# Causal attention inside a long fused network: the four value products of a head group in one block at the group's end, its maxima turned and split at its beginning

**Trace summary.** The page is one execution under the profiler, slowest core; times in us unless marked ns, Lnnn a source line. Parts: engine busy times, 40 slices in busy tenths (PEclk is TensorE's granted clock), DMA queues, the critical chain, the costliest instruction groups (busy, mean ns, idle before and its releaser), DMA issues. The chain is left out here.

```text
span 2401.0 us, 44539 instructions
## 1 busy us (share of the span) xinstructions
PE 2084.7 (87%) x15328; PEld 1612.0 (67%) x15328; DVE 1642.8 (68%) x3066; ACT 1280.1 (53%) x2221; POOL 711.1 (30%) x688
## 2 busy tenths in 40 slices
PE   5969777999986899869998567999985499999998
PEld 4758633555555788769998223454454399999998
DVE  2867756787835776636665697777735777777775
ACT  2434443666653444235554233666642088888885
POOL 1423200232310000037886001222310145555553
PEclk8989888999998899979999787999987799999999
DMA  3000024221203000086565343122104367777774
GB/s 124 1 0 0 0 80 111 55 57 51 58 1 111 1 1 1 22 200 103 116 98 66 103 109 79 52 58 50 50 1 129 123 202 223 221 223 221 220 223 96
DMA packets 176772, 218.55 MB, mean 91 GB/s; under 512 B 34057, under 2 KB 152498, under 8 KB 176242
## 3 DMA queue, kind: packets, MB, share of 16 engines
q1 hardware_dynamic: 146290, 175.19, 23.8%
q0 software_dynamic: 30336, 41.44, 10.6%
HBM read 161.25 MB, written 54.79 MB: 90 GB/s over the span
## 5 line engine op out<-in xcount | busy, mean ns | idle before, releaser
L1414 ACT ACTIVATE L_attn_probs<-L_attn_ps_t 128x512 f32<-128x512 f32 x640 | 370.2, 599 | 233.6 <-PE L_attn_ps_t L1332 228.5
L1314 PE MATMUL L_attn_ps_m<-L_attn_k,L_attn_q 96*128 96x512 bf16 (+3 forms) x1024 | 277.5, 312 | 35.0 <-DMA L_attn_k<-L_k_parts 29.3
L1279 POOL TENSOR_SCALAR_AFFINE_SELECT L_attn_probs<-L_attn_probs 128x512 f32<-128x512 f32 x256 | 153.3, 635 | 452.9 <-ACT L_attn_probs L1414 452.9
L1332 PE MATMUL L_attn_ps_t<-L_attn_q,L_attn_k 98*128 98x512 bf16 (+3 forms) x1024 | 245.7, 301 | 3.4 <-ACT L_attn_probs L1414 3.1
L1314 PEld LDWEIGHTS L_attn_ps_m<-L_attn_k,L_attn_q 96*128 96x128 bf16 x1024 | 102.2, 100 | 205.1 <-issue 156.2
L2462 POOL DMA_INDIRECT out<-L_experts_result,L_moe_give x78 | 161.3, 2068 | 208.5 <-DVE L_experts_result L2634 196.6
L1455 DVE TENSOR_REDUCE L_attn_top<-L_attn_ps_m 128x2 f32<-128x1024 f32 x128 | 156.6, 1223 | 73.7 <-PE L_attn_ps_m L1316 71.5
L1316 PE MATMUL L_attn_ps_m<-L_attn_causal,L_attn_ident 128*128 128x128 bf16 x1024 | 198.4, 225 | 0.0
L1356 PE MATMUL L_attn_ps_v<-L_attn_probs,L_attn_v 128*32 128x512 f32 (+3 forms) x2048 | 193.5, 453 | 3.6 <-POOL L_attn_probs L1279 3.0
L2741 POOL DMA_INDIRECT L_experts_token<-L_moe_rows,L_moe_take x80 | 81.6, 1019 | 377.4 <-POOLq L1778 325.2
L2480 PE MATMUL L_experts_ps_y<-L_experts_w_high,L_experts_hT_low 128*128 128x256 f32 x624 | 179.6, 288 | 0.0
(11 more groups left out here) (435 smaller groups left out, 6042.8 us busy)
## 6 DMA issues: line engine op xcount, KB each, us to landing
L_staged_w<-L_ffn_w SPq DMA_DIRECT2D x78, 1024.0 KB, 7.7
L_attn_q<-L_q_parts SPq DMA_DIRECT2D x64, 192.0 KB
L_attn_q<-L_q_parts SPq DMA_DIRECT2D x64, 128.0 KB
L_moe_rows<-L_moe_ln_normed SPq DMA_DIRECT2D x16, 512.0 KB, 3.0
L_q_parts<-L_qkv_q_parts SPq DMA_DIRECT2D x32, 192.0 KB, 2.9
L_q_parts<-L_qkv_parts SPq DMA_DIRECT2D x32, 192.0 KB, 3.1
load_ring<-x SPq DMA_DIRECT2D x8, 512.0 KB, 4.0
L_attn_q<-L_q_parts SPq DMA_DIRECT2D x64, 64.0 KB
```

The source lines that it names most:

```text
L1279: return pool.affine_select(out=block, in_=block, compare_op=ALU.is_ge, fill=0.0, base=0, pattern=columns, channel_multiplier=-1)
L1314: pe.matmul(bank[:, at:at + width], q[j][0:96, head, qb * P:(qb + 1) * P], k[j][0:96, 0:width], start=True, stop=False)
L1332: last = pe.matmul(bank[:, at:at + width], k[j][0:98, kb * P:(kb + 1) * P], q[j][0:98, head, kb * P:S], start=True, stop=True)
L1414: act.activation(probs[j % 2][:, place[unit], :], ps_t[:, n % 2, :], ACT.Exp, scale=scale).then_inc(exped, 1)
```

**Timings so far.**

| what | value |
|---|---|
| median of 3 runs | 2397.37 us (2393.83 to 2398.58) |
| the profiled execution's own time | 2402.66 us |
| span of its profile | 2401.0 us |
| TensorE busy over the span | 2084.7 us (87%) |
| VectorE busy | 1642.8 us (68%) |
| ScalarE busy | 1280.1 us (53%) |
| GpSimd busy | 711.1 us (30%) |
| attention of layer 2 | from about 390 to 700 us of the span |
| attention of layer 3 | from about 1465 to 1770 us of the span |

**Reference program.**

```python
q = rotate(x @ Wq.T)          # 16 heads of 16, tokens in 8 sequences of 512
k, v = rotate(x @ Wk.T), x @ Wv.T        # 4 key/value heads, each for 4 query heads
scores = einsum('bqhd,bkhd->bhqk', q, k) / 4
p = softmax(where(key <= query, scores, -inf), axis=-1)
out = einsum('bhqk,bkhd->bqhd', p, v) * (g_slc + g_swa)[..., None]
return out.reshape(B, S, 256) @ Wo.T
```

**Modification.** The three positions behind steps 4, 6 and 8 are given up: all four key blocks of the value products stand behind step 9. The maxima of the next group are turned before step 0, and split before the first reduction. Normalising stands behind the third reduction of a turn. Nothing is added or left out, no semaphore count changes, and ScalarE, GpSimd and SyncE keep their order. The loop over the turns in the kernel has the same shape.

```diff
@@ attention
-    TOPS_AT, TURN_AT, WEIGH_AT = 2, 5, (4, 6, 8, 9)
+    TURN_AT, WEIGH_AT = 5, {9: (0, 1, 2, 3)}
@@ tensor: unit
+                    if tops:
+                        turn_tops(u + 1, (j + 1) % 4, first_tops)
                     for n in range(UN):
                         if maxima:
                             max_bank(u + 2, (j + 2) % 4, n // 2, n % 2, False)
                         exp_unit(u, j, n, first)
-                        if n == TOPS_AT and tops:
-                            turn_tops(u + 1, (j + 1) % 4, first_tops)
                         if n == TURN_AT and turn:
                             turn_out(u - 2, (j + 2) % 4, tops)
                         if n in WEIGH_AT and weigh:
-                            weigh_values(u - 1, (j + 3) % 4, WEIGH_AT.index(n), first_weigh)
+                            for kb in WEIGH_AT[n]:
+                                weigh_values(u - 1, (j + 3) % 4, kb, first_weigh)
@@ vector: unit
+                    if tops:
+                        split_tops(u + 1, (j + 1) % 4, first_tops)
                     for n in range(SW):
                         if maxima:
                             reduce(u + 2, (j + 2) % 4, n, False)
-                        if n == 1 and tops:
-                            split_tops(u + 1, (j + 1) % 4, first_tops)
-                        if n == 3 and turn:
+                        if n == 2 and turn:
                             normalise(u - 2, first_norm)
```

**Estimate beforehand.** Attention was taken as bound by TensorE's own list, which does not always stream. Saving 0.60 us a turn in layer 2 and 0.78 in layer 3 over 29 turns gives 40.0 us: 2397.4 to 2357 us, range 2345 to 2380.

**Effect.** The edit saved 1.5% of the run time.

The changed kernel took 2362.3 us in the median of 4 runs (2356.8 to 2363.1), against 2397.0 of the kernel before (4 runs): a ratio of 0.9852, 95% interval 0.9834 to 0.9870. In five further rounds it took 2358.9 us against 2400.6, a ratio of 0.9820 (0.9805 to 0.9836). So it is 35 to 42 us faster; 2357 us was predicted.

The account below looks back on a forecast made before the run.

Parts of the forecast that it names:

- the first case: Whole kernel: the gain comes as summed, 2346 to 2367 us; chance 0.70.
- Four changes a turn at 0.25 us each: TensorE, value products before the change: entering the strips costs 0.10 us, leaving 0.15, in all 1.00 of 9.09 us.
- No cost between adjacent key blocks: TensorE, gathered value products: boundaries between key blocks cost 0 (bounds 0.00 and 0.25 us), so the block takes 2.28 us.
- The second rival: Key-block boundaries not free at full clock: three show 0.13 us of loads each, giving 2380 us; chance 0.12.
- VectorE's walk: VectorE's operations through the new turn: done at 7.8 us in layer 2, 8.1 in layer 3; TensorE asks about 8.5.
- The new wait of 0.15 us: TensorE at the third sweep's first half bank waits for the first reduction: 0.15 us a turn, bounds 0 and 0.38.
- The turn: New attention turn in either layer: 5.96 + 0.10 + 2.28 + 0.15 = 8.49 us.
- The edges at nothing: Starts and ends of both layers: no net effect, plus or minus 4 us; starts cost some 1 to 2 us.
- The clock: TensorE's granted clock in the steady stretch of the changed kernel: expected to stay at 1.00.
- the fifth rival: TensorE's clock falls to 1.2 GHz in the value-product block: 2481 us every turn, 2419 every second turn; chance 0.07.

Follow-up runs that it names:

- norm_only: Kernel before with only the normalisation moved, from behind a turn's fourth reduction to behind its third; 2396.1 us, ratio 0.9988 to the kernel before.
- after_norm_late: Changed kernel, but normalising stands behind the fourth reduction of a turn, as before the change; 2359.3 us, ratio 0.9830 to the kernel before.
- tops_in_block: Changed kernel, but the next group's maxima are turned between the third and fourth key blocks (turns 1 to 29); 2374.2 us, 0.9894 to the kernel before.

**Why the prediction was right.**

The forecast was the first case, 2346 to 2367 us, and both medians of the changed kernel lie in it. By its steps:

- *Four changes a turn at 0.25 us each.* Right. The experiment that adds one measured 0.24 us.
- *No cost between adjacent key blocks.* Right, though it had been seen at half clock only: the loads are spaced by 0.32 us for 768 columns at 2.4 GHz, and the block took 2.30 us where 2.28 stood in the sum. The second rival, 0.13 us of loads at each boundary, did not occur. The Trainium skill's page "TensorE: Matmul & The Clock Gate", section "Part 3: Packing small matmuls — row/col tiling", says that a load overlaps a running matmul only where the row groups differ; the trace does not agree, since the loads (0.13 us) lie within the 0.32 us of a pass. The same section also lets a load be pulled ahead when it targets the background weight buffer, which the prediction left out; whether that is at work here no run shows.
- *VectorE's walk.* Right to 0.1 us at every point. Counted from L1341 at 505.25, the first reduction started at 1.08 (1.10 in the text), the third at 3.47 (1.10 + 1.14 + 1.21 = 3.45), the normalisation at 4.61 (4.6), and the last result was there at 7.76 (7.8). The spare 0.7 us in layer 2 was as stated, and 0.4 in layer 3, where the last reduction ended at 1605.99 and L1341 came at 1606.36.
- *The new wait of 0.15 us.* The weight loads stood idle 0.24 us at 507.61. The product there started at 507.61, and the exponentials' scores before it began at 507.27 and stream for 0.213 us, so the products were held up by 0.13 us. In the same way the 0.38 us that the prediction has TensorE stand in layer 3 before the change is idle time of the weight loads; the turn there was only 0.20 us longer than in layer 2.
- *The turn.* 8.49 was forecast, 8.46 measured in both layers. Layer 3 lost its extra wait, as said; norm_only shows that moving the normalisation would have done that alone.
- *The edges at nothing.* From the first half bank of maxima to the last turned output, the two attentions took 309.1 + 315.3 = 624.4 us before and 290.8 + 291.4 = 582.2 after, 42.2 less. From the third start of L1341, which is in turn 1, to its last in turn 30, it was 531.7 us before and 490.9 after: 40.8 us less over 29 turns in each layer, where 40.0 was forecast. What is left for the edges is 1.4 us gained, inside the 4 us either way. But this is luck in part, since two larger terms cancel. With 1.60 us taken off before the change for the place of L1341 behind step 2, the starts of the two layers cost 2.6 and 3.1 us, where 1 to 2 each were named, and the ends gained 2.9 and 4.2 us. Part of the last is the clock: the last value products of layer 3 ran at 1.2 GHz before, and the stretch that holds them now is at full clock. Why it did not fall there this time was not looked into:

```profile
1715.00:1728.00 13.00, 10.11 (x110) 4.41 (x99) 1.71 (x6) 7.10 (x13) 4.18 (x8) 1.00 0.00 0
```

- *The clock.* It stayed at 1.00 in the steady turns; the fifth rival did not occur.

One thing the prediction did not say, although its walk held it: it priced the block by its changes into the strips and back, and treated the earlier split as something that "stands in a time in which VectorE has nothing else". The experiments show that the edits do not add. By the turns of layer 2, the block alone makes a turn 0.07 us longer and the earlier turning alone 1.10 us longer, the normalisation alone changes nothing, the first two together (after_norm_late) make it 0.63 us shorter, and so do all three.

What stays open is why the first four runs gave 35 us and the next five 42. The turns, which came out the same in each profile of a kernel, give 42; the scatter of the medians, measured at 0.2% above, is enough for the difference.

**What to carry to other kernels.**

Look for the time that is the same in blocks of different size: four sizes of one product, each with the same 0.15 us behind it, were enough (with 0.10 us ahead of it) to price a change that no wait in the profile names. Before gathering such work in one block, ask which engine it kept fed or waited for by being spread out, and lay that engine's list next to the new order: here the gain came only with a second edit that cost 74 us by itself. And put the gathered block where another engine's last result is due, so that it serves as the cover.

**What the runs showed of the hardware.**

- Going from products on the whole array to fp32 products in four strips of 32 columns cost 0.10 us behind a bf16 product (502.85 to 502.95 in the changed kernel) and 0.09 us behind an fp32 one (tops_in_block); going back cost 0.15 us to a bf16 product and 0.17 to an fp32 one (2.30 us less 2.13 of streaming). Between key blocks that all use the strips nothing was lost, at 1.2 GHz as at 2.4 GHz. The Trainium skill's page "TensorEngine Tiling (Array Packing)", section "Key Properties", has the rule: a change of tiling mode drains TensorE, a change of tile does not. The trace agrees, and 0.24 us for the pair is the price here.
- At such a change the weight load starts only with its product (505.24 and 505.25), where elsewhere it starts a product ahead (the load at 505.25 for the product at 505.36). So in the time that is lost neither a load nor a product is recorded as starting.
- The whole of it is recorded as busy: TensorE stands at 200.00 of 200 us before, and at 180.00 of 180 after, with 7% more work done per microsecond. A full busy column did not mean a full stream.
